# Separate engine programs for the last graph's attention, in a graph-network and attention kernel

## The edit

The last step gets its own program on TensorE, ScalarE, VectorE and the sync engine; all other steps stay as they are.

- TensorE: the values and value transposes of graph 30 go ahead of x1's transposes, with 8 and 9 identity products behind each. The scores of heads 0 to 3, 8 and 9 are computed directly from the query and key parts (three products for each half of the rows, 32 rows deep); heads 4 to 7, 10 and 11 still go by the stack. The transposes of the heads go to banks 0 and 1.
- Sync: copies only for those six heads; the store of graph 30 stands behind the copies of heads 4 and 5; the last store is made in two halves, each on its own signal.
- ScalarE and VectorE: an own order; VectorE copies the even heads, ScalarE the odd ones (before: VectorE heads 0 and 2).
- VectorE does the last addition and the last normalisation, which GpSimd did.

```diff
+LAST_ON_VECTOR = tuple(range(0, HEADS, 2))
+DIRECT = (0, 1, 2, 3, 8, 9)
...
         @block.sync
...
+            def stack_head(h, g):
+                c, slot = divmod(h, HPC)
+                sp.wait_ge(sig["qk_filled"], count("qk_filled", g, (0, 0, HPC)[c]))
+                waits_apart(sp)
+                sp.wait_ge(sig["qk_lo"], count("qk_lo", g, c + 1))
+                for block, pair in enumerate((slice(1, 3), slice(1, 4, 2), slice(0, 3, 2))):
+                    sp.dma_start(qk_stack[block * HD:block * HD + HD, c % 2, slot, :, :].bitcast(F32),
+                                 qk[slot * HD:slot * HD + HD, c, pair, :].bitcast(F32)).then_inc(sig[f"stacked{h}"], 16)
...
+            def store_rows(i, g):
+                sp.wait_ge(sig["out_ready"], count("out_ready", g, i + 1))
+                sp.dma_start(out[g][i * P:(i + 1) * P, :], o[:, i, :]).then_inc(sig["out_stored"], 16)
+
             def body(t, n, gat, gnn, more, older):
+                if not gnn:
+                    stack_head(4, t)
+                    stack_head(5, t)
+                    store(t - 1)
+                    for h in (6, 7, 10, 11):
+                        stack_head(h, t)
+                    return
...
-            store(B - 1)
-            sp.wait_ge(sig["out_stored"], 16 * B)
+            store_rows(0, B - 1)
+            store_rows(1, B - 1)
+            sp.wait_ge(sig["out_stored"], 16 * (B - 1) + 2 * 16)
...
         @block.tensor
...
+                def direct_scores(h):
+
+                    chunk, slot = divmod(h, HPC)
+                    rows = slice(slot * HD, slot * HD + HD)
+                    free_last_scores(h)
+                    pe.wait_ge(sig["qk_lo"], count("qk_lo", t, chunk + 1))
+                    for i in range(SC):
+                        for k, (q_part, k_part) in enumerate(((1, 2), (1, 3), (0, 2))):
+                            last = nc.tensor.matmul(last_scores(h)[:, i * S:(i + 1) * S],
+                                                    qk[rows, chunk, q_part, i * P:(i + 1) * P],
+                                                    qk[rows, chunk, k_part, :], start=k == 0, stop=k == 2)
+                    last.then_inc(sig["qk_filled"], 1)
...
+                if not gnn:
+                    for h in range(HEADS - 3, HEADS):
+                        head_transpose(h, t - 1)
+                    head_values(1, t - 1)
+                    head_values(2, t - 1)
+                    wait_shared_free(pe, "x1t", 1, t, n, gat, gnn)
+                    keep_clock(8, 0)
+                    transpose_values(1, t - 1)
+                    transpose_values(2, t - 1)
+                    keep_clock(9, 0)
+                    transpose_x1(0)
+                    transpose_x1(1)
+                    transpose_x1(2)
+                    query_key(0)
+                    query_key(1)
+                    scores_of(0)
+                    scores_of(1)
+                    scores_of(2)
+                    values(0)
+                    transpose_last(0)
+                    scores_of(3)
+                    query_key(2)
+                    transpose_last(1)
+                    scores_of(4)
+                    values(1)
+                    transpose_last(2)
+                    scores_of(5)
+                    transpose_last(3)
+                    scores_of(6)
+                    head_values(0, t)
+                    transpose_last(4)
+                    scores_of(7)
+                    transpose_values(0, t)
+                    transpose_last(5)
+                    scores_of(8)
+                    transpose_last(6)
+                    scores_of(9)
+                    transpose_last(7)
+                    scores_of(10)
+                    head_values(1, t)
+                    transpose_last(8)
+                    scores_of(11)
+                    transpose_values(1, t)
+                    transpose_last(9)
+                    transpose_last(10)
+                    transpose_last(11)
+                    head_values(2, t)
+                    transpose_values(2, t)
+                    return
...
         @block.scalar
...
+                if not gnn:
+                    copy_values(1, t - 1)
+                    copy_values(2, t - 1)
+                    x1_transposed(0)
...
+                    query_key(0)
+                    query_key(1)
+                    heads(0, 1, 2, 3)
+                    query_key(2)
+                    copy_last(1)
+                    heads(4)
+                    copy_last(3)
+                    heads(5)
+                    copy_values(0, t)
+                    heads(6)
+                    copy_last(5)
+                    heads(7, 8)
+                    copy_last(7)
+                    heads(9)
+                    copy_values(1, t)
+                    heads(10)
+                    copy_last(9)
+                    heads(11)
+                    copy_last(11)
+                    copy_values(2, t)
+                    return
...
         @block.vector
...
+                def normalise_last():
+
+                    dve.wait_ge(sig["root2_ready"], count("root2_ready", t, 1))
+                    for i in range(SC):
+                        nc.vector.tensor_scalar(o[:, i, :], o[:, i, :], mv2[:, i, 0:1], root2[:, i:i + 1],
+                                                ALU.subtract, ALU.mult).then_inc(sig["out_ready"], 1)
+
+                def last():
+                    shift_rows()
+                    add_x()
+                    block_stats()
+                    sums_inverted(1, t - 1)
+                    sums_inverted(2, t - 1)
+                    normalise_x1()
...
+                    read_values(1, t - 1)
+                    read_values(2, t - 1)
+                    query_key(0)
+                    head_max(0)
+                    query_key(1)
+                    head_max(1)
+                    head_max(2)
+                    out_stats(t - 1)
+                    values(0)
+                    copy_last(0)
+                    head_max(3)
+                    query_key(2)
+                    head_max(4)
+                    values(1)
+                    copy_last(2)
+                    head_max(5)
+                    head_max(6)
+                    copy_last(4)
+                    head_max(7)
+                    sums_inverted(0, t)
+                    read_values(0, t)
+                    head_max(8)
+                    copy_last(6)
+                    head_max(9)
+                    head_max(10)
+                    copy_last(8)
+                    sums_inverted(1, t)
+                    read_values(1, t)
+                    head_max(11)
+                    copy_last(10)
+                    sums_inverted(2, t)
+                    read_values(2, t)
+                    add_last()
+                    out_stats(t)
+                    normalise_last()
...
-            add_x1(B - 1, 2)
             last_root(B - 1)
-            normalise_out(B - 1)
```

More of the change, by code:

```diff
@@ L115, in slot_freed, with pt_copied @@
     return 1 if h >= PT_SLOTS else 0
[L118 to L122, removed]
+def pt_copied(h, g=None):
+    on_vector = LAST_ON_VECTOR if isinstance(g, int) and g == B - 1 else PT_ON_VECTOR
+    if h in on_vector:
+        return "pt_dve", on_vector.index(h) + 1
+    return "pt_act", h + 1 - sum(k < h for k in on_vector)
 def ring_read(use):
@@ L261, in with_bank, with last_scores, last_transposed @@
             return chunk + 1 if alone else DC
+        def last_scores(h):
+            return psum[:, RING_BANK + h % 3, :]
+        def last_transposed(h):
+            return psum[:, h % 2, :]
         def transposed(bank, g):
@@ L386, in node_rows, with keep_clock @@
                 return last
-            def keep_clock(times):
+            def keep_clock(times, bank=PV_BANK):
                 for _ in range(times):
-                    nc.tensor.matmul(psum[:, PV_BANK, 0:P], ident[:], ident[:], start=True, stop=True)
+                    nc.tensor.matmul(psum[:, bank, 0:P], ident[:], ident[:], start=True, stop=True)
             def wait_ring_free(what, h, g):
@@ L411, in head_values @@
                 for h in range(chunk * HPC, chunk * HPC + HPC):
-                    name, k = pt_copied(h)
-                    if h % HPC == HPC - 1 or name != pt_copied(h + 1)[0]:
+                    name, k = pt_copied(h, g)
+                    if h % HPC == HPC - 1 or name != pt_copied(h + 1, g)[0]:
                         pe.wait_ge(sig[name], count(name, g, k))
@@ L544, in transpose_head, with free_last_scores @@
                         head_transpose(h, t)
+                def free_last_scores(h):
+                    if h < 3:
+                        wait_ring_free("qk", h, t)
+                    else:
+                        pe.wait_ge(sig["max_done"], count("max_done", t, h - 2))
+                def direct_scores(h):
[9 more added lines that the diff above has]
+                    last.then_inc(sig["qk_filled"], 1)
```

(68 more changed lines are left out.)

5 lines of the change are left out of this document (removed).

## What the kernel has to compute

```python
# for each graph; _L0_gnn_ref: two layers of
u = where(upper, h @ m_left.T, h @ m_right.T) / sqrt(384)      # m_* = h @ W_*[l].T
a = exp(u) * adj;  a = a / (a.sum(2) + 1e-10)
h = relu(layer_norm(a @ (h @ W_lin[l].T + b_lin[l])))
x1 = layernorm(x + h)
# _L1_gnn_ref, 12 heads of 32
q, k, v = heads(x1 @ Wq + bq), heads(x1 @ Wk + bk), heads(x1 @ Wv + bv)
s = where(adj > 0, q @ k.T / sqrt(32) + beta * adj, -9e15)
out = layernorm(x1 + softmax(s) @ v)
```

## Where the time went without the edit

| | us |
|---|---|
| median of 3 runs (lowest, highest) | 1765.38 (1763.73, 1766.82) |
| the profiled execution's time | 1768.39 |
| its span | 1766.7 |
| TensorE busy in the span | 1728.8 |
| TensorE busy in 1690 to 1700 (granted clock 1.00) | 10.00 |
| TensorE busy in 1700 to 1710 (0.85) | 4.00 |
| TensorE busy in 1710 to 1720 (0.64) | 6.26 |
| TensorE busy in 1720 to 1730 (1.00) | 9.34 |
| TensorE busy in 1730 to 1740 (0.71) | 6.05 |
| TensorE busy in 1740 to 1750 (0.78) | 8.14 |
| TensorE busy in 1750 to 1760 (0.91) | 3.89 |

### Its profile

The page is one execution under the profiler, slowest core; times in us unless marked ns, Lnnn a source line. Parts: engine busy times, 40 slices in busy tenths (PEclk is TensorE's granted clock), DMA queues, the critical chain, the costliest instruction groups (busy, mean ns, idle before and its releaser), DMA issues. The chain is left out here.

```text
span 1766.7 us, 45874 instructions
## 1 busy us (share of the span) xinstructions
PE 1728.8 (98%) x13326; PEld 1636.1 (93%) x13326; DVE 1399.8 (79%) x4381; ACT 1002.2 (57%) x2868; POOL 563.0 (32%) x886
## 2 busy tenths in 40 slices
PE   8999999999999999999999999999999999999975
PEld 8999999999999999999999999999999999999964
DVE  5878877878878878778878778888778888778773
ACT  4456655556655556655556655566655566655554
POOL 0133333333333333233333223333324333333312
PEclk9999999999999999999999999999999999999987
DMA  5222332223332223332223332223232223232212
GB/s 182 55 67 78 92 78 68 71 71 80 83 86 64 71 71 84 83 83 64 71 71 87 82 82 64 71 71 91 77 86 60 72 73 92 77 79 64 70 50 72
DMA packets 132190, 136.76 MB, mean 77 GB/s; under 512 B 21697, under 2 KB 119745, under 8 KB 132161
## 3 DMA queue, kind: packets, MB, share of 16 engines
q1 hardware_dynamic: 132160, 136.41, 28.9%
HBM read 48.24 MB, written 12.58 MB: 34 GB/s over the span
## 5 line engine op out<-in xcount | busy, mean ns | idle before, releaser
L759 ACT ACTIVATE probs_sb<-scores_sb,neg_max_sb 128x256 f32<-128x256 f32 x768 | 383.6, 502 | 115.8 <-DVE neg_max_sb L1137 115.8
L1137 DVE CUSTOM_DVE_ANT_0 scores_sb<-psum,amask_sb 128x256 f32<-128x256 f32 x768 | 291.5, 421 | 120.1 <-PE psum L537 101.7
L370 PE MATMUL psum<-act_hi_sb,w_hi_sb 128*128 128x256 f32 x1152 | 333.8, 290 | 0.7 <-DVE act_lo_sb L1047 0.4
L372 PE MATMUL psum<-act_hi_sb,w_lo_sb 128*128 128x256 f32 x1152 | 325.9, 283 | 0.0
L371 PE MATMUL psum<-act_lo_sb,w_hi_sb 128*128 128x256 f32 x1152 | 325.7, 283 | 0.0
L404 PE MATMUL psum<-ident_sb,probs_sb 128*128 128x128 f32 x1536 | 229.5, 277 | 5.8 <-ACT probs_sb L759 3.8
L370 PEld LDWEIGHTS psum<-act_hi_sb,w_hi_sb 128*128 128x128 f32 x1152 | 219.7, 191 | 1.5 <-issue 0.6
L371 PEld LDWEIGHTS psum<-act_lo_sb,w_hi_sb 128*128 128x128 f32 x1152 | 220.1, 191 | 0.0
L372 PEld LDWEIGHTS psum<-act_hi_sb,w_lo_sb 128*128 128x128 f32 x1152 | 219.8, 191 | 0.0
L404 PEld LDWEIGHTS psum<-ident_sb,probs_sb 128*128 128x128 f32 x1536 | 178.4, 141 | 26.4 <-ACT probs_sb L759 11.8
L748 ACT ACTIVATE qk_sb<-psum,bqk_col_sb 128x256 fp32r<-128x256 f32 x192 | 80.9, 472 | 205.9 <-PE psum L372 205.8
(11 more groups left out here) (120 smaller groups left out, 4410.6 us busy)
## 6 DMA issues: line engine op xcount, KB each, us to landing
qk_stack_sb<-qk_sb SPq DMA_DIRECT2D x1152, 64.0 KB, 2.0
xt_raw_sb<-xt SPq DMA_DIRECT2D x32, 384.0 KB, 3.5
x_rows_sb<-x SPq DMA_DIRECT2D x32, 384.0 KB, 3.1
out<-o_sb SPq DMA_DIRECT2D x32, 384.0 KB, 2.7
adj_rows_sb<-adj SPq DMA_DIRECT2D x32, 256.0 KB, 2.6
adjt_rows_sb<-adjt SPq DMA_DIRECT2D x32, 256.0 KB, 2.6
probs_t_sb<-w_gnn SPq DMA_DIRECT2D x2, 576.0 KB, 5.2
probs_t_sb<-w_qkv SPq DMA_DIRECT2D x2, 576.0 KB, 7.2
```

What stands on the lines that cost most here:

```text
L370: nc.tensor.matmul(dst, a_hi, b_hi, start=first, stop=False)
L372: return nc.tensor.matmul(dst, a_lo, b_hi, start=False, stop=last)
L759: last = nc.scalar.activation(probs[:, k % 3, i, :], scores[:, k % 3, i, :], ACT.Exp, bias=neg_max[:, k, i:i + 1], scale=-1.0, accum_out=p ...
L1137: last = nc.vector.tensor_tensor_reduce(out=scores[:, h % 3, i, :], in0=ring("qk", h)[:, i * S:(i + 1) * S], in1=amask[:, i, :], scale=-1. ...
```

## Expected

The prediction took the sync queue's stack copies to bound the last graph's attention. Gains of 7.3 (heads), 2.4 (normalisation) and 1.0 us (addition, split store) summed to 10.7 us, giving 1754.7 us, range 1750 to 1759 at 8 in 10.

## Timing with the edit

The kernel needs nearly the same time, 0.41% less.

| kernel | median of the runs, us | ratio to before, 95% interval | x1's first transpose of graph 31 | span | from that transpose to the end |
|---|---|---|---|---|---|
| before | 1766.82 (5 runs; 1765.33 over the 20 beside the first experiments) | | 1713.74 | 1766.7 | 52.96 |
| changed | 1758.55 | 0.9959 [0.9947, 0.9970] | 1708.43 | 1755.8 | 47.37 |

The change made the kernel faster: 0.41%, or 0.0041 x 1765.4 = 7.2 us by the ratio, with an interval of 5.3 to 9.4 us. The median stands inside the predicted range of 1750 to 1759; the gain of 10.7 us that was summed up lies outside the interval.

A forecast was written before the change was run, and what follows sets the result against it.

The forecast's parts named there:

- the gain of 10.7 us that was summed up: Whole last stage: 7.3 us from the heads, 2.4 from VectorE's normalisation, 1.0 from its addition and the split store.
- bounded by the sync queue: Last graph's attention: stack copies at 0.685 us each, three per head, set the pace; extra direct-score products should cost little.
- First exponential near 1722 instead of 1730: Start of the last graph's heads: first query-key about 2.5 us earlier; direct heads 0 to 2 reach ScalarE near 1722, not 1730.07.
- the idle time before x1 was expected to remain at about 4 us: TensorE before x1: value products move into 7.99 us of idle, leaving about 4 us, so identities will not keep the clock up.
- The store of graph 30 ready near 1730.5: Sync queue, middle: the store waits for VectorE's statistics and GpSimd's normalisation until near 1730.5; twelve copies behind take 8.2 us.
- The last head's scores start near 1740.7, 7.7 us earlier: TensorE, last head: its scores follow the twelve copies behind the store and start near 1740.7, 7.7 us earlier.
- ScalarE's last exponential 7.3 us earlier: ScalarE, held at head 6 until about 1736, then has six heads and copies left; last exponential ends some 7.3 us earlier.
- Tail 3.4 us shorter: After the heads: VectorE's 0.87 us normalisation replaces GpSimd's 3.30, minus 2.4; VectorE's addition and split store give some 1.0 more.
- x1 comes ready at the same 1713.7: Start of the last graph's stage: x1 is ready at an unchanged 1713.7, because VectorE's chain is the same.

## Afterwards

### Why the prediction was right in direction and too large in size

The stage runs from the first transpose of x1 of the last graph to the end: 52.96 us before, 47.37 after, so 5.6 us were won in the traces, where the prediction had summed up 10.7; timed, the kernel is at 0.9959 of before [0.9947, 0.9970], which is 7.2 us.

The main cause of the missing 5.1 us, 3.2 of them, is a chain of waits that the new engine programs put ahead of head 6, the first head whose copy stands behind the store: its exponential started 25.5 us after x1's first transpose where the prediction implied 22.3. The table cuts the stage at that exponential's start and at the end of the last head's exponential; the forecast's row is worked out from its times, each other row from one trace.

| us | to head 6's exponential | from there to the last exponential's end | from there to the end | stage |
|---|---|---|---|---|
| before | 26.7 | 11.6 | 14.7 | 53.0 |
| forecast | 22.3 | 8.7 | 11.3 | 42.3 |
| changed | 25.5 | 10.1 | 11.7 | 47.4 |
| two counts of waits corrected | 22.8 | 10.1 | 11.8 | 44.7 |
| second value projection in an own PSUM bank | 22.6 | 10.8 | 12.1 | 45.5 |
| both | 21.8 | 11.6 | 11.9 | 45.3 |
| both, and the copies of heads 6 and 7 ahead of the store | 19.9 | 10.1 | 11.9 | 41.9 |

- The stage was said to be bounded by the sync queue, with gaps on the other engines, so that more products cost little. That fits the end of the heads before: the 36 copies took 0.68 us each, and the last head's scores waited for one, 34.7 us after x1's first transpose. It doesn't fit their start, where the first scores followed TensorE's earlier work without a wait. And as the ground for the new sum it was too narrow: only the queue's waits were priced, not those that the new programs put between TensorE, VectorE and ScalarE.
- First exponential near 1722 instead of 1730, 8.3 us after x1's first transpose. Measured 7.9 us (16.3 before). The size was right, one reason was wrong, so there is luck in it: the idle time before x1 was expected to remain at about 4 us and the clock to fall. The eight and the nine identity products that stand ahead of x1 took 2.05 and 2.17 us, the idle was 1.69 us, and the clock stood at 1.00 through x1 and the first projections. That the nine were needed for that wasn't shown: without them the stage took 47.43 us against 47.37, in an execution whose work before x1 ran later anyway.
- The store of graph 30 ready near 1730.5, 16.8 us after x1's first transpose, with twelve copies behind it. Right: the store was issued 16.0 us after it.
- "The last head's scores start near 1740.7, 7.7 us earlier", and ScalarE's last exponential 7.3 us earlier. This step failed: 2.6 us in both. Of the 4.7 us that the last exponential is short, 3.2 lie ahead of head 6's exponential. The cause is a chain of waits that the diff put there: VectorE took the first value projection by the fourth signal of the projections, which in the new order belongs to the third query-key chunk; head 3's maximum stood behind that, the third chunk's parts stood behind head 3, and TensorE stood 4.0 us for those parts, because the second value projection uses the same PSUM bank, and then ran at the lower clock (granted 0.50 from 1728 to 1732). With the two counts alone put right the wait fell to 2.07 us, head 6's exponential came 2.7 us earlier, and the stage fell to 44.65 us; with the second value projection in a bank of its own instead, it fell to 45.45 us. The timed medians were 1756.6 and 1758.0 us against 1758.6, with overlapping intervals, so the traces carry this and not the times.
- The other 1.4 us: the six heads from there on took 10.1 us, where 8.7 were implied without a sum. The granted clock stood at 1.00 from 1732 to 1744, and no trace got below 10.1, so this term was too short; what makes up the 10.1 us stays open.
- The store's place was priced in the forecast, and it was the next limit. With counts and bank both put right TensorE stood 3.40 us for head 6's copy behind the store and then ran at the lower clock, so the stage stayed at 45.25 us. With heads 6 and 7 copied ahead of the store as well it took 41.93 us, 11.0 us less than before the change, timed at 1753.3 us and 0.9936 of before [0.9919, 0.9952]. That comes near 10.7 us by another way than the forecast's: head 6 came 2.4 us earlier than forecast, and the heads behind it and the tail took 2.1 us more.
- Tail 3.4 us shorter. Measured 3.0: the normalisation fell from 3.30 to 0.87 us as forecast, but the last value products took 1.93 us at the lower clock instead of 1.07, which took back 0.9 us.
- "x1 comes ready at the same 1713.7". It came at 1708.4, and the new last step can't have done that before it ran: at the first graph the two traces already stood 4.3 us apart. The spans alone (1766.7 and 1755.8) would have made the sum of 10.7 us look exact.

Two rules of the Trainium skill bear on this. "DMA: Bandwidth & Descriptors" says, in the section Anatomy of one DMA, that "any semaphore wait happens on the issuing sequencer before dispatch"; the trace agrees, as the sync queue issued nothing for 2.8 us (1721.6 to 1724.4) while the store waited for its rows and copies stood ready behind it. "TensorE: Matmul & The Clock Gate" says in Part 1, on the 32x32 sub-arrays and queue depths, that ScalarE's and VectorE's queues are strictly first in, first out; the trace agrees, as head 3's scores were done near 1719.1 and VectorE idled 1.79 us with their maximum behind the value projection.

### What to carry to other kernels

When an order of work is rewritten, look again at every wait that counts signals: a count belongs to a place in the producer's order. One that is now too high delays, with no other sign than an engine idle past the time when its data were done (VectorE here: done near 1718, taken at 1721.5). One that is too low shows nothing until the wait that covers it goes: here ScalarE's count for the third query-key chunk was one too low, covered only by VectorE's that was one too high. When a queue stops being the limit, price the waits between the engines' new programs too, and look for the entry in a queue that waits for late data ahead of entries that are ready. Compare a changed stage from a common event inside it, since here the executions differed by up to 5.3 us before the stage began.

### What the runs showed of the hardware that was not expected

With all heads' scores computed directly, TensorE was busy for 10.00 of 10 us in two stretches running and the granted clock still stood at 0.50, the 1.2 GHz level, for 30 us (1731 to 1761). What ran there from 1731.8 on were products of 32 rows, transposes and value products of 32 columns; in the changed kernel, with its stack products of 96 rows among them, it stood at 0.50 from 1728 to 1732 and at 1.00 from 1732 to 1736. But the kind of product doesn't decide it alone: three of ten executions of the same kernel ended some 9 us earlier, at a mean granted clock of 0.994 to 0.995 instead of 0.986 to 0.987. What decides is not shown. Part 1 of "TensorE: Matmul & The Clock Gate" in the Trainium skill puts it that activity releases the throttle; the trace doesn't agree if a busy engine is taken for activity.
